# From a state-space scan to an expert layer: one batch's rows and routing moved ahead, the other's moved between the experts

## What was changed

In batch 0, the gated addition, the statistics, the roots and the normalisation are done in the scan slots 50, 52, 54 and 56, and its rows are transposed ahead of the last slot. The last group's four output blocks go to four PSUM banks in a drain of their own; between them stand the routing products of batch 0. For batch 1 the gated addition and the statistics come at the end of the drain, and roots, normalisation, transposes, routing and turned weights come between the items 0 to 7 of the experts. The expert weights are loaded once the last products of the scan are done, the first three tiles ahead. The pairwise comparison is replaced by `max` and `match_replace` for each block of 128 tokens, in both expert layers; the selection matrix comes from memory as bf16 and is not cast. Buffers are placed in another order. Cut to its core:

```diff
@@ SyncE
                 if L == 0:
-                    sp.wait_ge(q["x1_done"], 1)
+                    sp.wait_ge(q["py"], N)
+                    sp.wait_ge(q["rc_step"], 3 * N)
+                    sp.wait_ge(q["yc_done"], N)
...
-                sp.dma_start(selw, io["sel"]).then_inc(q["d_sel"], 16)
-                sp.dma_start(w13[:, 0:n, 0:io[f"w13_{L}"].shape[2]], io[f"w13_{L}"]).then_inc(q["d_w13"], 16)
-                sp.wait_ge(q["sel_done"], L + 1)
+                early = 3
+                w = io[f"w13_{L}"]
+                sp.dma_start(w13[:, 0:early, 0:w.shape[2]], w[:, 0:early]).then_inc(d_wA[L], 16)
+                sp.dma_start(sel[:].bitcast(u16), io["sel"]).then_inc(q["d_sel"], 16)
+                sp.dma_start(w13[:, early:n, 0:w.shape[2]], w[:, early:n]).then_inc(q["d_w13"], 16)
                 sp.dma_start(w2[:, 0:n, :], io[f"w2_{L}"]).then_inc(q["d_w2"], 16)
@@ TensorE
+            def turned_rows(n, b, ft, out):
+                pe.wait_ge(q["xh_done"], n * B + b + 1)
+                for t in range(TB):
+                    last = nc.tensor.transpose(out[:, t * P:(t + 1) * P],
+                                               acc[:, b * TB + t, ft * P:(ft + 1) * P], ident)
+                last.then_inc(q["tr_done"], 1)
...
-            for s in range(N + 6):
+            for s in range(N + 2):
+                if s == N + 1:
+                    pe.wait_ge(q["cv_step"], 3 * N)
+                    pe.wait_ge(q["gs_done"], N)
+                    for ft in range(KT):
+                        turned_rows(1, 0, ft, bank[ft])
                 scan_slot(s)
+            def drain():
+                k = N // HG - 1
+                pe.wait_ge(q["wo_done"], N)
+                pe.wait_ge(q["yb_done"], N)
+                pe.wait_ge(q["oa_done"], TB * k)
+                out_product(0, k, bank[DRAIN[0]])
+                pe.wait_ge(q["rc_step"], 3 * N)
+                pe.wait_ge(q["sq_add"], 3 * (k + 1))
+                square_sums(k)
+                out_product(1, k, bank[DRAIN[1]])
+                routes(0, 0, bank[3])
+                pe.wait_ge(q["yc_done"], N)
+                out_product(2, k, bank[DRAIN[2]])
+                pe.wait_ge(q["xT_done"], N)
+                pe.wait_ge(q["xdt_done"], N)
+                out_product(3, k, bank[DRAIN[3]])
...
+                def second_batch(m):
+                    free = bank[3 * ((m + 1) % 2) + 2]
+                    if m in (2, 3, 4, 6):
+                        pe.wait_ge(q["fs_c"], m + 2)
+                    if m in (2, 3):
+                        turned_rows(1, 1, m - 2, free)
+                    if m == 4:
+                        routes(0, 1, free)
+                    if m == 6:
+                        turned_weights(0, 1, free)
...
                 for m in range(B * nf):
                     if m + 2 < B * nf:
+                        if L == 0 and m + 2 == nf:
+                            pe.wait_ge(q["hts_done"], 8)
+                            pe.wait_ge(q["cbT_done"], B)
+                        if L == 0 and m in (3, 4):
+                            pe.wait_ge(q["hT_done"], 4 + KT + m - 2)
+                        if L == 0 and m == 5:
+                            pe.wait_ge(q["rt_act"], 2)
                         products(m + 2)
                         select(m + 2)
+                    if L == 0:
+                        second_batch(m)
@@ ScalarE
+                if L == 0:
+                    act.wait_ge(q["yc_done"], N)
+                    for ft in range(KT):
+                        modulated(1, 0, 0, ft, bank[ft])
+                    gate(0, bank[3][:, 0:TB * E])
...
+                for f in range(3):
                     high_half(f)
+                act.wait_ge(q["d_w13"], 16 * (L + 1))
+                for f in range(3, nf):
+                    high_half(f)
...
                 for m in range(B * nf):
                     hidden(m)
+                    if L == 0 and m in (3, 4):
+                        modulated(1, 0, 1, m - 3, bank[3 * (m % 2) + 2])
+                    if L == 0 and m == 5:
+                        gate(1, bank[5][:, 0:TB * E])
@@ VectorE, scan slots
+                if s == N - 14:
+                    gated_rows(0)
+                if s == N - 12:
+                    row_stats(0, 1)
+                if s == N - 10:
+                    row_roots(0, 1)
+                if s == N - 8:
+                    normal_rows(0, 1)
@@ VectorE, experts
+                def two_best(crit, b0, b1):
+                    part = slice(b0 * TB, b1 * TB)
+                    for t in range(b0 * TB, b1 * TB):
+                        last = nc.vector.max(best[:, t, :], crit[:, t, :])
+                    link(last)
+                    link(nc.vector.memset(best[:, part, 2:8], -NEG))
+                    for t in range(b0 * TB, b1 * TB):
+                        last = nc.vector.match_replace(rest[:, t, :], best[:, t, :], crit[:, t, :], NEG)
+                    nc.vector.memset(comb[:, part, E:E1], 1.0)
+                    link(last)
+                    link(nc.vector.scalar_tensor_tensor(out=comb[:, part, 0:E], in0=rest[:, part], scalar=NEG,
+                                                        in1=pr[:, part], op0=ALU.is_equal, op1=ALU.mult))
...
                 if L == 0:
+                    k = N // HG - 1
+                    for ft in range(KT):
+                        split_part(1, 0, ft)
+                    link(nc.vector.memset(zerob[:], 0.0))
+                    for step in range(ROOT):
+                        root_step(step, k)
+                    dve.wait_ge(q["rg_step"], ROOT * (k + 1))
+                    for t in range(2):
+                        dve.wait_ge(q["out_done"], TB * k + t + 1)
+                        out_added(t, k, bank[DRAIN[t]])
+                    scores(0)
+                    two_best(prb, 0, 1)
+                    for t in range(2, TB):
+                        dve.wait_ge(q["out_done"], TB * k + t + 1)
+                        out_added(t, k, bank[DRAIN[t]])
+                    weight_pieces(0, 1)
+                    dve.sem_inc(q["zb_done"], 1)
+                    gated_rows(1)
+                    keep_weights(0, bank[7][:, 0:S // 2])
+                    row_stats(1, B)
...
-                nc.vector.tensor_tensor(cmpa[:], theirs, own, ALU.is_gt)
-                link(nc.vector.tensor_tensor(cmpb[:], theirs, own, ALU.is_equal))
-                link(nc.vector.tensor_tensor(cmpb[:], cmpb[:], lower, ALU.mult))
-                link(nc.vector.tensor_tensor(cmpa[:], cmpa[:], cmpb[:], ALU.add))
-                link(nc.vector.tensor_reduce(rank[:], cmpa[:], mybir.AxisListType.X, ALU.add))
...
+                def second_batch(m):
+                    if m == 0:
+                        row_roots(1, B)
+                        normal_rows(1, B)
+                    if m in (4, 5):
+                        split_part(1, 1, m - 4)
+                    if m == 5:
+                        scores(1)
+                        two_best(prb, 1, B)
+                    if m == 6:
+                        weight_pieces(1, B)
+                    if m == 7:
+                        keep_weights(1, bank[5][:, :])
```

More of the change, by code:

```diff
@@ L396, in _, with routes, turned_weights @@
             modulation(0)
+            def turned_rows(n, b, ft, out):
[4 more added lines that the diff above has]
+                last.then_inc(q["tr_done"], 1)
             def transposed_rows(n):
                 for b in range(B):
-                    pe.wait_ge(q["xh_done"], n * B + b + 1)
                     for ft in range(KT):
[L403 to L407, removed]
+                        turned_rows(n, b, ft, bank[b * KT + ft])
+            def routes(L, b, out):
+                pe.wait_ge(q["hT_done"], 4 * (2 * L + 1) + KT * (b + 1))
+                for t in range(TB):
+                    for kt in range(KT):
+                        last = nc.tensor.matmul(out[:, t * E:(t + 1) * E], hT[:, kt, (b * TB + t) * P:(b * TB + t + 1) * P],
+                                                router[:, L, kt, :], start=kt == 0, stop=kt == KT - 1)
+                last.then_inc(q["rt_p"], 1)
+            def turned_weights(L, b, out):
+                pe.wait_ge(q["cp_done"], B * L + b + 1)
+                cT_ = out.bitcast(bf16)
+                for t in range(TB):
+                    last = nc.tensor.transpose(cT_[0:PIECES * E1, t * P:(t + 1) * P],
+                                               cpb[:, b * TB + t, :, :].rearrange("p a e -> p (a e)"), identb[:])
+                last.then_inc(q["cpT_p"], 1)
             pe.wait_ge(q["d_cst"], 16)
@@ L500, in group_slot, with out_product, square_sums @@
                     meet(gq, bank[7])
+            def out_product(t, k, out):
+                for m in range(HG):
+                    last = nc.tensor.matmul(out[:, 0:D], yb[:, HG * (k % 2) + m, t * P:(t + 1) * P],
```

(99 more changed lines are left out.)

85 lines of the change are left out of this document (34 added, 51 removed).

## The program it belongs to

```python
# end of the mixer: gated, normalised by groups, projected
h32 = y * silu(gate)
g = h32.reshape(b, s, 8, 512)
h32 = (g * rsqrt(mean(g * g, -1) + EPS)).reshape(b, s, 4096)
x = x + ga * (norm_w * h32 @ out_proj_w.T)
# expert layer 0
h = layernorm(x) * (1 + cb) + sb
scores = sigmoid(xf @ gate_w.T)                      # xf: (1024, 256), 8 experts
_, sel = top_k(scores + expert_bias, 2)
top_scores = take_along_axis(scores, sel, 1)
# for each expert e and the tokens that chose it, input scaled by its score
h = silu(rin @ w1[e].T) * (rin @ w3[e].T); out = h @ w2[e].T
x = x + gb * (routed + shared)
# expert layer 1, after the attention
routing = softmax(xf @ w_router); top 2, renormalised
out_e = silu(xf @ w1[e]) @ w2[e]; final = shared + sum_e comb[:, e] * out_e
```

## Where the time went without the edit

| what | value |
| --- | --- |
| median of 3 runs | 1118.6 us |
| the profiled execution's own time | 1124.9 us |
| its span | 1122.9 us |
| TensorE busy | 914.9 us (81%) |
| VectorE busy | 891.4 us (79%) |
| ScalarE busy | 616.3 us (55%) |
| GpSimd busy | 515.3 us (46%) |

### Its profile

One profiled execution on the slowest core, in us unless ns is written; L12 is line 12 of the kernel. 1 busy time (PEld: TensorE's weight loads), 2 busy tenths in 40 slices (PEclk: granted clock), 3 DMA queues, 4 the chain that ended last, 5 costly groups with the idle time before them and its releaser, 6 DMA issues. The chain is left out here.

```text
span 1122.9 us, 16807 instructions
## 1 busy us (share of the span) xinstructions
PE 914.9 (81%) x5377; PEld 614.3 (55%) x5454; DVE 891.4 (79%) x1663; ACT 616.3 (55%) x1312; POOL 515.3 (46%) x496
## 2 busy tenths in 40 slices
PE   5867899999999999999999658995169567836996
PEld 5635677767777767676767434453142252224554
DVE  5488999999999999998888496658989787567453
ACT  2247778777777777777777132222538526704111
POOL 0224766766776667777667243220800140007332
PEclk9689999999999999999999968996579767965999
DMA  6002321322222222213232030000100000012001
GB/s 244 33 10 75 95 75 58 84 86 76 75 73 79 76 76 89 81 57 95 76 94 58 0 138 1 1 1 29 28 1 1 0 2 0 1 52 81 1 1 38
DMA packets 33964, 60.14 MB, mean 54 GB/s; under 512 B 3490, under 2 KB 15778, under 8 KB 33058
## 3 DMA queue, kind: packets, MB, share of 16 engines
q1 hardware_dynamic: 33880, 59.10, 16.6%
HBM read 57.12 MB, written 1.18 MB: 52 GB/s over the span
## 5 line engine op out<-in xcount | busy, mean ns | idle before, releaser
L1354 DVE SCALAR_TENSOR_TENSOR u<-bank,chn,u 128x511 f32<-128x511 f32 (+2 forms) x192 | 142.8, 744 | 3.5
L1825 POOL TENSOR_TENSOR xbuf<-xbuf,dec 128x384 f32<-128x384 f32 x64 | 53.3, 833 | 160.2 <-ACT xbuf L938 135.4
L552 PE MATMUL bank<-wB,yb 128*128 128x256 f32 x512 | 124.4, 387 | 2.0 <-DVE acc L1412 2.0
L439 PE MATMUL bank<-hTs,wA 128*128 128x512 bf16 x456 | 120.3, 381 | 4.0 <-DVE u L1354 1.0
L552 PEld LDWEIGHTS bank<-wB,yb 128*128 128x128 f32 x512 | 94.0, 194 | 14.1 <-DVE acc L1412 3.5
L1885 POOL TENSOR_TENSOR hfl<-hf 128x512 bf16<-128x512 f32 x44 | 45.8, 1041 | 116.5 <-DVE hf L1536 62.9
L439 PE MATMUL bank<-hTs,w13s 128*128 128x512 bf16 x354 | 91.0, 405 | 7.6 <-DVE hTs L1209 3.1
L1835 POOL TENSOR_TENSOR yb<-yv,gs 128x512 f32<-128x512 f32 x64 | 81.8, 1277 | 8.9 <-DVE yv L1381 8.8
L1873 POOL TENSOR_TENSOR w13s<-w,w13s 128x256 bf16<-128x256 f32 (+1 forms) x22 | 23.9, 1118 | 134.2 <-ACT w13s L1001 134.1
L938 ACT ACTIVATE xbuf<-bank,dtv 128x128 f32<-128x128 f32 x256 | 72.9, 370 | 20.7 <-PE bank L532 20.5
L948 ACT ACTIVATE rel<-csb,cs 128x128 f32<-128x128 f32 x256 | 82.2, 413 | 0.0
(11 more groups left out here) (241 smaller groups left out, 2250.1 us busy)
## 6 DMA issues: line engine op xcount, KB each, us to landing
csb<-csd SPq DMA_DIRECT2D x64, 256.0 KB, 3.5
wA<-in_win SPq DMA_DIRECT2D x64, 256.0 KB, 3.8
wB<-in_wob SPq DMA_DIRECT2D x16, 512.0 KB, 5.5
w<-in_w SPq DMA_DIRECT2D x2, 1664.0 KB, 7.6
w<-in_w SPq DMA_DIRECT2D x1, 2304.0 KB, 9.1
CB<-in_wbc SPq DMA_DIRECT2D x1, 2048.0 KB, 13.6
yb<-in_wmod SPq DMA_DIRECT2D x1, 1536.0 KB, 9.1
Btok<-in_wmod SPq DMA_DIRECT2D x1, 1536.0 KB, 16.5
```

The lines of the kernel that those rows point to most:

```text
L439: last = nc.tensor.matmul(out, wpart(a, kt), hpart(c, kt), start=n == 0, stop=n == 5)
L552: last = nc.tensor.matmul(bank[6][:, 0:D], yb[:, HG * (k % 2) + m, t * P:(t + 1) * P], wB[:, k % 2, m, :], start=m == 0, stop=m == HG - 1)
L1354: nc.vector.scalar_tensor_tensor(out=u[:, n % 2, d:S], in0=bank[0][:, 0:S - d], scalar=chn[:, hid, 3 - d:4 - d], in1=u[:, n % 2, d:S], op0 ...
L1825: nc.gpsimd.tensor_tensor(Xw[:, n % 2, :].rearrange("p (t n) -> p t n", n=P), Xdt[:, n % 2, 0:S - P].rearrange("p (t n) -> p t n", n=P), d ...
```

## A guess before measuring

Scan end to first expert item was taken as latency-bound, one chain after another. 32 us earlier, less 4.5, 5 and 1 to 2, nets 21; with 4 from the second layer, 25: 1118.6 to about 1094 us, range 1086 to 1103.

## Measured

Faster: a run takes 1.3% less time than it did.

The changed kernel takes 1105.9 us (median of 4 runs, 1105.6 to 1110.4) where the kernel before takes 1118.4 us: 12.5 us less, a ratio of 0.9867 with a 95% interval of 0.9836 to 0.9898. The forecast was 1094 us.

What follows compares the result with a forecast made beforehand.

Steps and rivals of the forecast that it cites:

- the cost in the scan: In the scan: 8 us more VectorE work, in slots where it is busy 11.8 to 13.9 of 15 us, costs 1 to 2 us.
- the gain in the second expert layer: In the second experts layer: the shorter comparison and the missing selection cast gain an estimated 4 us.
- The stage between scan and experts: From scan end to first expert item: shortened at four points, first hidden operation about 647 us, 32 us earlier.
- the rival's thought: Scan and batch 1's insertions: 8 us stretch the scan in full, waits eat the gain, near 1121 us; chance of slower 0.02.
- a second loss: In batch 1's insertions: the rival had some ten cross-engine waits cost 2 us each, with no slack on TensorE.
- Batch 1 between the experts: In the experts' items: batch 1's work costs 4.5 us on TensorE, waits and low halves of weights on GpSimd 5 us.

## Afterwards

### Why the prediction was wrong

The forecast was 1094 us, the time 1105.9. It had named the right stage and sized it well. The step that failed was the cost in the scan, taken as "mostly hidden", 1 to 2 us, and measured at 8.7; after it the gain in the second expert layer, 4 us forecast and 0.2 measured. Against the forecast of 25 us the stages of the traces sum to 14.4: 7.2 us of the gap lie in the scan and 3.8 in the second layer, and the rest is small.

The stages run between these marks: `yv` is a VectorE operation near the end of each head's work in the scan, `sS` the first hidden operation of an item in the first expert layer (ScalarE), `hf` a VectorE operation of an item, used for the second. They are read from one trace of each kernel.

**The stage between scan and experts: right.** The forecast had the first hidden operation 32 us earlier. From the last `yv` of the scan to that operation the time went from 53.91 to 23.25 us, 30.7 us less, and this is the main cause of the gain. Undone one at a time, its parts cost in this stage: the first layer's weights loaded behind the second batch's addition again, 9.0 us; one bank for the drain's four output products, 5.7 us; batch 0's rows, transposes and routing back behind the last slot, 10.5 us. They overlap, so they need not add up to 30.7. The shorter comparison and the missing cast were not undone in this layer, so their share here is not measured.

**The scan: wrong, 8.7 us and not 1 to 2.** The forecast set 8 us of VectorE work against windows in which VectorE was busy 11.8 to 13.9 of 15 us, and took the rest for room. The work was 10.2 us, in four lumps: addition 3.16, statistics 2.05, roots 2.69, normalisation 2.25. With batch 0's rows left out of the scan the last sixteen heads took 122.3 us, with them 131.6; before the change 123.0. So the rows cost 9.3 us.

The average busy share did not say where the idle time lay. In a round of four slots of the kernel before, VectorE's waits for TensorE between one `yv` and the next came to nothing in the first, 0.4 us in the second, 0.8 in the third and 2.5 in the fourth. Two of the four lumps, the addition and the roots, stood in slots without a wait, on the path from VectorE's `Mm` (an operation just ahead of `yv`) to TensorE, and cost their whole length, 5.8 us. The other two stood in slots with 0.8 us of waits, just ahead of the slot with the long one: their `yv` came 3.2 us later and the next one made up 1.4, so they cost 1.8 of 4.3 us. The last 1.7 us are a fall of TensorE's clock: behind a wait of TensorE of 2.57 us for the `yv` after the roots the granted clock was 0.50 at 554 to 556 us. The four kernels with the lumps all show such a fall behind a lump, the kernel without the rows and the one with the small pieces show none in these slots. It is not peculiar to the lumps, since the kernel before and the one with the rows behind the scan had a fall in this stretch too, which cost 0.7 us each.

Cut into pieces of 0.2 to 1.4 us and put into the slots that had a wait, the same work cost 3.7 us in place of 9.3, and VectorE no longer waited for TensorE at all. Size and place were changed together, so it is not shown which of them gave how much.

This is the largest part of the miss, and it also takes away the point of the move in lumps: with batch 0's rows back behind the scan the kernel takes the same time (ratio to the kernel before 0.9869, against 0.9867), since the scan gets 8.6 us back and the drain loses 10.5, of which the first layer's items return 2.1 (0.5 up to the tenth, and 1.6 because the clock did not fall behind it). By the stages the move clearly pays only in pieces. That the rows had to be paid for somewhere was the rival's thought, only there it was joined to a second loss that did not come.

**Batch 1 between the experts: right in size.** Forecast 9.5 us (4.5 on TensorE, 5 for waits and GpSimd), measured 8.7 us from the first to the last item; how it splits between the two terms is not measured. Of these 7.1 us come up to the tenth item. The timeline of the changed kernel shows the first of them:

```profile
659.74 1.38 DVE L1276 TENSOR_SCALAR acc<-x_sb,mv,rstd 128x256 f32<-128x256 f32 x4
...
661.03 0.69 DVE L1667 TENSOR_TENSOR ua<-bank,sS 128x512 f32<-128x512 f32 x1
...
662.35 0.63 ACT L1109 ACTIVATE fth<-ua 128x512 f32<-128x512 f32 x1 [7.21 <-DVE uc L1668]
```

Roots and normalisation of batch 1 stand between the first and the second item on VectorE, and ScalarE waits 7.21 us for the second. The remaining 1.6 us, from the tenth to the last item, come with a fall of the clock and are no fixed cost of the insertions, so a part of the agreement in size is luck. At the change of batch TensorE waits 2.45 us for VectorE, and then the windows (columns: length, busy time of TensorE, its weight loads, VectorE, ScalarE, GpSimd, granted clock, DMA share, GB/s) show:

```profile
708.00:710.00 2.00, 2.00 (x10) 1.29 (x9) 1.25 (x3) 0.63 (x1) 0.00 (x0) 0.50 0.00 0
```

The kernel with batch 0's rows behind the scan and the one with the pairwise comparison in the second layer have the same code for these items. There the granted clock stays 1.00 (in the second behind a wait of 2.44 us), and the stretch takes 37.5 us as before the change, against 39.2.

**The second expert layer: 4 us forecast, 0.2 us measured.** The shorter comparison and the missing cast brought the first hidden operation 2.9 us forward, and 2.6 us were lost between it and the last. With the pairwise comparison put back the way to the first operation was 3.5 us longer, so this gain is real. The loss behind it goes with TensorE's clock, at two places. At the start of the stage the granted clock is 0.50 (1.2 GHz) in both kernels, and comes back 6.6 us behind the first `hf`, where it came back after 3.8 us before the change: 1.3 us. At the change of batch it was 0.50 at 1060 to 1062 us, behind a wait of 2.0 us for VectorE, and the step from one `hf` to the next was 6.02 us there and 4.35 before; with the two steps ahead of it, 1.3 us. The same two losses separate all eight traces. The stage took 78.0 to 78.5 us in three traces (the kernel before, the one with the pairwise comparison, the one with the late weights) and 81.2 us in five. What decides the clock is open: it is not the comparison, since one of the three has the short one. The Trainium skill, page "TensorE: Matmul & The Clock Gate", section on what is actually happening, says that the activity window is free-running and does not start with the kernel. By that rule the same wait can meet a fall of the clock or miss it, which agrees with these eight traces; none shows the window itself.

### What to carry to other kernels

Room for added work is read slot by slot, at the place in the engine's order where the work will stand: what ended the idle time just before the next step of the chain, and how long it was. A busy share of 79 to 93% in an engine that alternates with another does not make the rest room for any piece of work in any place: here 5.9 us of work in slots without a wait cost 5.8 us, and 4.3 us beside waits cost 1.8. If work must go there, cut it to the length of the waits; and before moving work out of a stage, compare what it costs at both ends, as here 10.2 us of work cost 9.3 us in the scan and 10.5 us behind it.

### What the runs showed of the hardware

Some small VectorE operations took five times as long while GpSimd was at work without a pause. The timeline of the changed kernel, in which GpSimd splits weights from 638.07 to 649.16:

```profile
642.69 1.09 DVE L1588 TENSOR_TENSOR cpt<-comb,cpb 128x36 f32<-128x36 f32 x1
643.82 1.07 DVE L1589 CAST cpb<-cpt 128x36 bf16<-128x36 f32 x1
644.92 1.09 DVE L1590 TENSOR_TENSOR cpb<-cpt,cpb 128x36 bf16<-128x36 f32 x1
645.93 2.22 DVE L1417 TENSOR_TENSOR acc<-acc,gm 128x1024 f32<-128x1024 f32 x1
```

The same operations with the weights loaded late, so that GpSimd stands still:

```profile
644.44 0.20 DVE L1589 TENSOR_TENSOR cpt<-comb,cpb 128x36 f32<-128x36 f32 x1
644.67 0.19 DVE L1590 CAST cpb<-cpt 128x36 bf16<-128x36 f32 x1
644.89 0.20 DVE L1591 TENSOR_TENSOR cpb<-cpt,cpb 128x36 bf16<-128x36 f32 x1
645.01 1.23 DVE L1418 TENSOR_TENSOR acc<-acc,gm 128x1024 f32<-128x1024 f32 x1
```

From the scores to the end of batch 1's gated addition, VectorE took 12.2 us in the first (638.07 to 650.24) and 6.4 us in the second (641.06 to 647.49). The waits between these dependent operations are the same; each of the three lengthened ones takes nearly as long as one GpSimd operation (11.09 us for nine). Not every operation is lengthened: the four `max` on 128x8 take 0.37 us in both, each `match_replace` 0.15, and two additions from PSUM banks 0.88 us. The Trainium skill, "GPSIMD Engine Reference", section "Specifications", says that GpSimd's interfaces to SBUF are shared with VectorE and that instructions with two SBUF inputs or in a two-port mode contend. The `tensor_tensor` rows agree with it, and so do the `max` and `match_replace`, which have one input; why the cast with one input takes 1.07 us, the rows alone do not say. So loading the weights early lengthens VectorE's chain by 5.7 us. What that costs is not measured. It is an estimate that at most 4.0 us of it reach the first hidden operation: from the end of the first two expert products to that operation the kernel with the late weights took 1.4 us and the changed kernel 5.4.
